# Building the 0/1 fetch matrices on VectorE by comparison in place of ScalarE by square and clamp

**Trace summary.** The page is one execution under the profiler, slowest core; times in us unless marked ns, Lnnn a source line. Parts: engine busy times, 40 slices in busy tenths (PEclk is TensorE's granted clock), DMA queues, the critical chain, the costliest instruction groups (busy, mean ns, idle before and its releaser), DMA issues. The chain is left out here.

```text
span 15818.3 us, 151696 instructions
## 1 busy us (share of the span) xinstructions
PE 6517.9 (41%) x34843; PEld 5648.1 (36%) x34843; DVE 8244.0 (52%) x27869; ACT 4198.6 (27%) x13295; POOL 11714.9 (74%) x12276
## 2 busy tenths in 40 slices
PE   8211111111200000000006999999836777777774
PEld 7211111111100000000006888888725555555553
DVE  8433333333366666767665666666524444444443
ACT  0000000000244444444433444444312222222221
POOL 5777777777577777777777777777677777777776
PEclk6555555555555555555558999999967666667666
DMA  1111111111244444444432222223212222222221
GB/s 36 41 44 46 44 44 41 44 45 44 82 130 129 131 129 131 129 130 130 129 106 56 65 63 65 65 63 66 58 46 67 66 65 67 65 66 67 64 66 40
DMA packets 717476, 1173.01 MB, mean 74 GB/s; under 512 B 241736, under 2 KB 448905, under 8 KB 716530
## 3 DMA queue, kind: packets, MB, share of 16 engines
q0 software_dynamic: 442288, 663.76, 17.6%
q1 hardware_dynamic: 274876, 506.44, 9.8%
HBM read 877.03 MB, written 292.27 MB: 74 GB/s over the span
## 5 line engine op out<-in xcount | busy, mean ns | idle before, releaser
L176 POOL DMA_INDIRECT spln_rows<-spline_rows,spln_idx x3125 | 2990.1, 957 | 1021.3 <-issue 951.0
L176 POOL DMA_INDIRECT edge_mlp_rows<-mlp_rows,edge_mlp_idx x3125 | 2953.9, 945 | 952.3 <-issue 952.3
L176 POOL DMA_INDIRECT gcn_rows<-node_rows,gcn_idx x2825 | 2680.5, 949 | 861.3 <-issue 860.6
L176 POOL DMA_INDIRECT attn_rows<-att_rows,attn_idx x2375 | 2291.2, 965 | 723.7 <-issue 723.7
L266 PE MATMUL attn_pick_out<-attn_pick_table,attn_pick_hot 125*128 125x400 f32 (+1 forms) x12000 | 2640.2, 363 | 0.0
L266 PEld LDWEIGHTS attn_pick_out<-attn_pick_table,attn_pick_hot 125*128 125x128 f32 x12000 | 2289.3, 193 | 102.4
L1166 DVE TENSOR_TENSOR_SCAN gcn_running<-g_keep,gcn_running,gcn_rows 128x25 f32<-128x25 f32 x4000 | 719.3, 258 | 2251.8 <-DMA gcn_rows<-node_rows,gcn_idx 2251.8
L608 PE MATMUL carry_ps<-g_ident,g_tail 128*32 128x128 f32 (+1 forms) x4 | 1.5, 384 | 3990.6 <-PEq L1270 3978.2
L709 PE MATMUL gcn_counts<-gcn_hot 128*128 128x100 bf16 x3200 | 323.4, 274 | 3038.1 <-DVE gcn_hot L697 3038.1
L608 PEld LDWEIGHTS carry_ps<-g_ident,g_tail 128*32 128x32 f32 (+1 forms) x4 | 0.5, 116 | 3991.7 <-issue 3991.7
L709 PEld LDWEIGHTS gcn_counts<-gcn_hot 128*128 128x128 bf16 x3200 | 294.4, 127 | 3064.1 <-DVE gcn_hot L697 3046.8
(11 more groups left out here) (328 smaller groups left out, 14444.8 us busy)
## 6 DMA issues: line engine op xcount, KB each, us to landing
attn_pick_digit<-digit_rows SPq DMA_DIRECT2D x750, 128.0 KB
run<-attn_running SPq DMA_DIRECT2D x125, 425.0 KB, 3.2
fill_rows<-gcn_zero_slot SPq DMA_DIRECT2D x125, 400.0 KB
run<-gcn_running SPq DMA_DIRECT2D x125, 400.0 KB
spln_rows<-spline_rows,spln_idx POOLq DMA_INDIRECT x3125, 2.8
run<-spln_running SPq DMA_DIRECT2D x125, 400.0 KB
edge_mlp_first_rows<-fill_rows SPq DMA_DIRECT2D x125, 400.0 KB, 4.2
edge_mlp_attr<-in_edge_attr SPq DMA_DIRECT2D x125, 400.0 KB, 4.9
```

The source lines that it names most:

```text
L176: pool.indirect_dma_start(rows[:, b, t, :], None, table, bass.IndirectOffsetOnAxis(ap=idx[:, b, t:t + 1], axis=0)).then_inc(gathered[b], 16)
```

**Starting point.**

- time, median of 3: 15,837.54 us (15,837.16 to 15,856.29)
- the profiled execution: 15,820.04 us, span 15,818.3 us
- GpSimd gather in the attention stage (L176): 2375, 965 ns each
- ScalarE square (L241): 1875, 495 ns each
- VectorE maximum (L281): 1500, 581 ns each
- TensorE fetch, matmul (L266): 12,000, 363 ns each

**Computes.**

```python
h_src = feat[src]
aij = dt @ (w2_W.T @ a_vec) + jnp.dot(a_vec, w2_b)      # dt = feat[dst] - feat[src]
ss = h_src @ w2_W.T + w2_b
m = jax.ops.segment_max(aij, dst, num_segments=n)
aexp = jnp.exp(aij - m[dst])
denom = jax.ops.segment_sum(aexp, dst, num_segments=n)
res = jax.ops.segment_sum((aexp / denom[dst])[:, None] * ss, dst, num_segments=n)
out = res + feat @ w1_W.T + w1_b
```

**Change tried.** The fifteen squares and three clamps of a slot on ScalarE become fifteen comparisons on VectorE, each of a 128x256 block of digits with the partition's own number (which is no longer negated). They come after the slot's maxima and before its scans. ScalarE keeps the index copies and the exponential.

```diff
     def own_numbers(self, dve):
-        dve.tensor_scalar(self.own[:, :], self.own_i[:, :], -1.0, None, ALU.mult).then_inc(self.own_ok, 1)
+        dve.tensor_copy(self.own[:, :], self.own_i[:, :]).then_inc(self.own_ok, 1)
...
-    def make(self, act, i, b):
+    def make(self, dve, i, b):
         n = i * SLOTS + b
         for u in range(UNITS):
-            wait(act, self.digit_in[u], (n + 1) * 32)
-            wait(act, self.picked, 2 * ((n - 1) * PICKED + (u + 1) * PAIR))
+            wait(dve, self.digit_in[u], (n + 1) * 32)
+            wait(dve, self.picked, 2 * ((n - 1) * PICKED + (u + 1) * PAIR))
             for q in range(BLOCKS + 1):
-                act.activation(self.hot[:, u, q, :], self.digit[:, u, q // BLOCKS, :], ACT.Square,
-                               bias=self.own[:, q:q + 1]).then_inc(self.apart, 1)
-            wait(act, self.apart, (n * UNITS + u + 1) * (BLOCKS + 1))
-            act.activation(self.hot[:, u, :, :], self.hot[:, u, :, :], ACT.Relu, bias=1.0, scale=-4.0).then_inc(
-                self.made, 1)
+                last = dve.tensor_scalar(self.hot[:, u, q, :], self.digit[:, u, q // BLOCKS, :],
+                                         self.own[:, q:q + 1], None, ALU.is_equal)
+            last.then_inc(self.made, 1)
...
             @block.scalar
...
                     for b in range(SLOTS):
-                        if b + 1 < SLOTS:
-                            p.make(act, i, b + 1)
-                        elif not final:
-                            p.make(act, i + 1, 0)
                         wait(act, gathered[b], (i + 1) * (16 * (T - PICKED)))
                         stage_ahead(act, g, idx, idx_ready, T, i + 1, b)
                         wait(act, exp_in, i * SLOTS + b + 1)
...
             @block.vector
...
                         p.take(dve, rows, i, b)
+                        if b + 1 < SLOTS:
+                            p.make(dve, i, b + 1)
+                        elif not final:
+                            p.make(dve, i + 1, 0)
                         wait(dve, p.taken, p.taken_by(i, b))
                         wait(dve, gathered[b], (i + 1) * (16 * (T - PICKED)))
```

More of the change, by code:

```diff
@@ L202, in __init__ @@
         self.out = m.ps("out", [P, banks, 512])
-        (self.far_ok, self.own_in, self.own_ok, self.apart, self.made, self.picked, self.taken) = (
-            m.sem(n) for n in "far_ok own_in own_ok apart made picked taken".split())
+        (self.far_ok, self.own_in, self.own_ok, self.made, self.picked, self.taken) = (
+            m.sem(n) for n in "far_ok own_in own_ok made picked taken".split())
         self.digit_in = m.sems("digit_in", UNITS)
@@ L1415, in _ @@
                     stage_ahead(act, g, idx, idx_ready, T, 0, b)
-                act.wait_ge(p.own_ok, 1)
-                p.make(act, 0, 0)
-                def slots(i, final=False):
+                @repeat(act, LOOPS)
+                def _(i):
                     for b in range(SLOTS):
-                        if b + 1 < SLOTS:
-                            p.make(act, i, b + 1)
-                        elif not final:
-                            p.make(act, i + 1, 0)
                         wait(act, gathered[b], (i + 1) * (16 * (T - PICKED)))
@@ L1428, in slots @@
                         act.activation(drift[:, :, :], drift[:, :, :], ACT.Exp).then_inc(exp_out, 1)
-                repeat(act, LOOPS - 1)(slots)
-                slots(LOOPS - 1, final=True)
             @block.gpsimd
@@ L1481, in _, with slots @@
                 dve.tensor_tensor(p.part(1), by_low, p.part(0), ALU.subtract).then_inc(part_ok, 1)
-                @repeat(dve, LOOPS)
-                def _(i):
+                dve.wait_ge(p.own_ok, 1)
+                p.make(dve, 0, 0)
+                def slots(i, final=False):
                     chain.loop(i, 8 * SLOTS)
@@ L1512, in _ @@
                         wait(dve, scanned[b], i + 1)
+                repeat(dve, LOOPS - 1)(slots)
+                slots(LOOPS - 1, final=True)
                 chain.end_loop(LOOPS)
```

**Outcome.** About level: a run takes 0.16% more time than it did.

| | median | range |
|---|---|---|
| before | 15,840.86 us | 15,831.46 to 15,856.29 |
| after | 15,867.74 us | 15,853.81 to 15,881.78 |

The ratio is 1.0016 with a 95% interval of 1.0009 to 1.0023: the kernel became slower by about 27 us, under 0.2%, but clear of the measurement's noise.

The account below looks back on a forecast made before the run. The prediction took GpSimd's gathers and the VectorE-TensorE loop, level at 24.1 us a slot, as the bound; 4.6 us back against about 4.8 added, plus 12 to 50 us of held gathers, gave 15,855 us, range 15,805 to 15,990.

Parts of the forecast that it names:

- level with GpSimd: Attention edge stage: GpSimd's 19 gathers and the VectorE-TensorE loop both take 24.1 us a slot, again level after the change.
- gathers held up by comparisons: GpSimd in the attention stage: a gather held for part of one comparison, 0.1 to 0.4 us a slot, 12 to 50 in all.
- TensorE's pause: Slot boundary: TensorE stands about 2.5 us for last maximum and five comparisons; with 20.9 us of matmuls, 23.4 us.
- The cost of the comparisons: VectorE, each slot: fifteen added 128x256 comparisons at 0.25 to 0.42 us, 3.8 to 6.3 us, about 4.8.
- The return of the exponential's wait: VectorE's 5.2 us a slot waiting for the exponential behind ScalarE's squares and clamps: under 0.6 stays, 4.6 us back.
- VectorE's sum: VectorE's total per slot in the attention stage stays as it was: 4.6 us back, about 4.8 us added.
- 3.45 us cast: VectorE cast of 3400 elements, under which a gather took 3.95 us; also used to price comparisons, about 1.0 ns an element.
- any gain was capped at some 15 us: Attention stage: GpSimd's 24.1 us a slot stays, so only VectorE's tail, some 15 us, can shrink.
- VectorE's tail: End of the attention stage: VectorE's work behind the last gather, some 15 us, the only part that can shrink.
- The way to the other side: Attention stage: comparison bursts hold gathers about 1.5 us a slot, or TensorE's pause makes the loop 25 us; 15,960 us.

**Why the prediction came near in time, and which of its steps were wrong.**

- **The main cause.** The forecast was 15,855 us, no real change; the kernel came to 15,867.7 us, 0.16% slower. In the attention stage TensorE and VectorE hand each other work. The change makes TensorE stand for 2.26 us at each slot boundary until the last maximum and the first five comparisons are through: its waits for matrices rose from 113.2 to 280.5 us. In return VectorE no longer waits for the exponential, and TensorE's waits for a free bank fell from 151.2 to 25.1 us. Together TensorE stood 305.7 us instead of 264.4, its matmuls took 2744 us as before (2745), and its stretch grew by 39.6 us; the kernel took 27 us more by the medians (ratio 1.0016, interval 1.0009 to 1.0023). With the same comparisons, but the first five moved ahead of the last two maxima, the ratio to before was 0.9972 (0.9961 to 0.9983): about 70 us less than the change as made.

- **The number came near in part by luck.** The prediction took the loop of TensorE and VectorE as level with GpSimd, and the only cost that it added was gathers held up by comparisons, 12 to 50 us. No gather to speak of was held up by them. The 27 us came from the loop that it had called level.

- **TensorE's pause was right, and "level" was 0.3 us off.** The prediction put 20.9 us of matmuls and a pause of about 2.5 us into a slot, 23.4 us, or 24 to 25 where the clock drops. Measured: a pause of 2.26 us, 0.2 us of waits for banks and 22.0 us of matmuls (2744.0 / 125), at a granted clock of 0.97. Single slots took 23.3 to 27.3 us from first matmul to first matmul. VectorE's slot took 24.37 us on average against 24.08 before. The prediction called this level with GpSimd's 24.1 us; in fact it is 0.3 us above the old loop, which over 125 slots is the loss (some 37 us in the profiled executions, which lie 39.6 us apart).

- **The cost of the comparisons was right.** Predicted 4.8 us a slot, measured 4.7 (588.0 us in all). The return of the exponential's wait was right too: 4.6 us a slot predicted, 4.9 measured (652.6 to 39.1 us). VectorE's sum stayed about level, and VectorE's sum was not what mattered: five comparisons more a slot, 1.5 us, cost about 375 us where TensorE waits for them and about 87 us where it does not.

- **Wrong: that comparisons would hold up GpSimd by 12 to 50 us.** They held it by nothing that shows. Taking every gather by what VectorE did 0.27 us after its start, some 440 gathers fell on comparisons and ran over 0.95 us by 0.7 us in sum. The prediction's reason, gaps between the comparisons, was not it either: they ran without one. The gathers that ran long were above all those under the multiplication of 128x800 elements by which VectorE weights the rows, which reads two tensors of SBUF: they ran over by 34.1 us in 102 gathers before, by 14.8 us in 87 after. The mean gather went from 965 to 956 ns, so GpSimd gained 20 us of busy time. The step that failed took a 3.45 us cast, under which a gather took 3.95 us, as the measure for comparisons a tenth as long. The Trainium skill, in "SBUF — State Buffer", section "SBUF: two separate sides", says that VectorE and GpSimd share a pair of SBUF ports, which a VectorE operation in a two-port mode holds against GpSimd for its whole length, and one with two SBUF inputs holds only against a GpSimd operation that reads SBUF. That a gather of usually 0.94 us took 1.57 us under the multiplication fits the second case, if a gather reads SBUF in that sense, which no run here shows. Which mode the cast and the comparisons ran in no run here tells.

- **Wrong: that any gain was capped at some 15 us.** The cap took GpSimd's 24.1 us a slot in the kernel before for a floor. With the exponential alone served earlier, and ScalarE still making the matrices, the kernel took 15,765.4 us against 15,822.0 before, 57 us less, with GpSimd at 23.86 us a slot. GpSimd never waits in the trace of before, yet a quarter microsecond of its slot was gathers stretched under VectorE's multiplication: 34.1 us before, 2.2 us in 90 gathers with the exponential served earlier. So the last gather was issued 32 us sooner (11,376.7 against 11,408.9 us). The other 22 us are VectorE's tail behind it, which shrank from 24.5 to 2.4 us and was put at some 15.

- **The way to the other side** was a loop of 25 us, 15,960 us, from held gathers or a longer pause of TensorE. Neither came: the gathers were not held, and the loop took 24.37 us. Nor did the clock take a part in it. More half columns began slow, 33 against 15, but TensorE's matmuls took 2744 us against 2745. Once five more comparisons had lengthened the pause to 3.8 us, the clock was the larger part of the loss: the granted clock was 0.88, and slower matmuls made up 194 of 357.5 us.

**What to carry to other kernels.**

Where two engines hand work to each other across a slot boundary, price the work by where it stands in the hand-over and not by the sum of its engine. Here moving the matrices off ScalarE made the kernel 27 us slower when the first piece that TensorE needs came behind the last maximum, and 44 us faster when it came ahead of the last two. An engine that waits for nothing may still run slower than its own limit, so take its floor from the operation's undisturbed duration, not from its mean: here 19 gathers of 0.94 + 0.30 us are 23.6 us, where the mean of the kernel before gave 24.1 and the fastest variant reached 23.86.

**What the runs showed that was not expected.**

- Five comparisons more in TensorE's pause, 1.5 us, cost 2.9 us a slot: the pause went from 2.26 to 3.78 us, 244 instead of 62 half columns took over 2.3 us, and the granted clock went from 0.97 to 0.88.
- Fifteen comparisons of 128x256 on VectorE left gathers at 0.94 us, while 73 of the 102 that met a multiplication of 128x800 with two SBUF inputs took over 1.0 us, the longest 1.74 us.
- ScalarE was busy for only 1265 of 3012 us, squares and clamps above all, and what cost time was their order: serving the exponential between them was worth 57 us, more than the 44 us of the better variant with comparisons.
